# Two cross-attentions of a four-layer kernel: bias products on two engines, q laid out by another, masks by 64x64 tiles, other orders

## The edit

In the first cross-attention one of the four products by exp(bias), that of bank 0, goes from POOL to VectorE; `lay_out_q` (q copied four times, each with other heads set to zero) goes from POOL to ScalarE as four activations; the exponentials run in the order of banks 3, 1, 0, 2. `xn` and `doubled` have four buffers in place of eight. In the second cross-attention each mask product of 128x128 by 512 columns becomes two of 64x64 by 512, on four quadrants of the array; the quadrants off the diagonal need a copy of the masks with its partition halves swapped, which four DMA transfers in `mask_stage` make. That stage now runs behind the first cross-attention, ahead of the wide layers. In both, the lists of all engines are put in another order, with smaller lags.

```diff
+        ORDER = (3, 1, 0, 2)
...
-            xn = [sb(f"xn{u}", [P, P]) for u in range(8)]
-            doubled = [sb(f"doubled{u}", [P, P]) for u in range(8)]
+            xn = [sb(f"xn{u}", [P, P]) for u in range(4)]
+            doubled = [sb(f"doubled{u}", [P, P]) for u in range(4)]
...
+            def times_bias(q):
+                k = ORDER[2]
+                wait(dve, "exp_done", q, 4, 3)
+                dve.tensor_tensor(prob[q % 2][:, k, :, :], prob[q % 2][:, k, :, :],
+                                  ebias.unsqueeze(1).broadcast_to([P, 4, P]), ALU.mult).then_inc(s["biased_first"], 1)
...
                     if within(i - 5, NSEQ):
-                        divide(i - 5)
+                        add_gated(i - 5)
+                    if within(i - 4, NSEQ):
+                        divide(i - 4)
+                    if within(i - 6, NSEQ):
+                        z_moments(i - 6)
                     if within(i - 2, NSEQ):
                         row_max(i - 2, 0)
-                    if within(i - 7, NSEQ):
-                        z_moments(i - 7)
-                    if within(i - 5, NSEQ):
-                        take_output(i - 5)
+                    if within(i - 3, NSEQ):
+                        times_bias(i - 3)
                     if within(i - 1, NSEQ):
                         rotate(i - 1)
+                    if within(i - 4, NSEQ):
+                        take_output(i - 4)
                     if within(i - 2, NSEQ):
                         row_max(i - 2, 1)
                         shifts(i - 2)
-                    if within(i - 6, NSEQ):
-                        add_gated(i - 6)
                 else:
-                    if within(i - 5, NSEQ):
-                        take_output(i - 5)
-                    if within(i - 3, NSEQ):
-                        row_max(i - 3, 1)
-                        shifts(i - 3)
                     if within(i - 4, NSEQ):
                         divide(i - 4)
                     if within(i + 4, NSEQ):
                         moments(i + 4)
-                    if within(i - 7, NSEQ):
-                        z_moments(i - 7)
                     if within(i - 2, NSEQ):
                         row_max(i - 2, 0)
+                    if within(i - 4, NSEQ):
+                        take_output(i - 4)
+                    if within(i - 2, NSEQ):
+                        row_max(i - 2, 1)
+                        shifts(i - 2)
+                    if within(i - 4, NSEQ):
+                        z_moments(i - 4)
...
-            def lay_out_q(q):
-                u = q % 2
-                wait(pool, "rot_ready", q)
-                pool.tensor_tensor(qm[u][:, :, :], qk[u][:, 0, :].unsqueeze(1).broadcast_to([P, 4, P]),
-                                   hmask.unsqueeze(2).broadcast_to([P, 4, P]), ALU.mult).then_inc(s["q_ready"], 1)
-
-            def times_bias(q, k):
-                u = q % 2
-                wait(pool, "exp_done", q, 4, k + 1)
-                pool.tensor_tensor(prob[u][:, k, :, :], prob[u][:, k, :, :],
+            def times_bias(q, n):
+
+                k = ORDER[n]
+                wait(pool, "exp_done", q, 4, n + 1)
+                pool.tensor_tensor(prob[q % 2][:, k, :, :], prob[q % 2][:, k, :, :],
                                    ebias.unsqueeze(1).broadcast_to([P, 4, P]), ALU.mult).then_inc(s["biased"], 1)
 
             if first:
                 pool.wait_ge(g["tables_loaded"], g["tables_count"])
             for i in range(-4, NSEQ + TAIL):
                 if first:
-                    if within(i - 4, NSEQ):
-                        for k in range(1, 4):
-                            times_bias(i - 4, k)
-                    if within(i - 8, NSEQ) and (i - 8) % GROUP == GROUP - 1:
-                        z_group_moments((i - 8) // GROUP)
+                    if within(i - 2, NSEQ):
+                        add_turned(i - 2)
+                        first_norm(i - 2)
+                    if within(i - 7, NSEQ) and (i - 7) % GROUP == GROUP - 1:
+                        z_group_moments((i - 7) // GROUP)
                     if within(i + 4, NSEQ) and (i + 4) % GROUP == GROUP - 1:
                         group_moments((i + 4) // GROUP)
                     if within(i - 3, NSEQ):
                         times_bias(i - 3, 0)
-                    if within(i - 1, NSEQ):
-                        add_turned(i - 1)
-                        lay_out_q(i - 1)
-                    if within(i, NSEQ):
-                        first_norm(i)
+                        times_bias(i - 3, 1)
+                        times_bias(i - 3, 3)
...
+            def lay_out_q(q):
+                u = q % 2
+                wait(act, "rot_ready", q)
+                for v in range(4):
+                    last = act.activation(qm[u][:, v, :], qk[u][:, 0, :], ACT.Copy, scale=hmask[:, v:v + 1])
+                last.then_inc(s["q_ready"], 1)
...
                 if first:
+                    if within(i - 1, NSEQ):
+                        take_xT(i - 1)
+                    if within(i - 11, NSEQ):
+                        normal_output(i - 11)
                     if within(i - 3, NSEQ):
                         take_shiftT(i - 3)
-                    if within(i - 1, NSEQ):
-                        take_xT(i - 1)
+                    if within(i - 2, NSEQ):
+                        lay_out_q(i - 2)
                     if within(i - 3, NSEQ):
+                        exponential(i - 3, 3)
+                        exponential(i - 3, 1)
                         exponential(i - 3, 0)
-                    if within(i - 5, NSEQ):
-                        take_gate(i - 5)
+                    if within(i - 4, NSEQ):
+                        take_gate(i - 4)
                     if within(i - 3, NSEQ):
-                        exponential(i - 3, 1)
                         exponential(i - 3, 2)
                     if within(i, NSEQ):
                         normal_inputs(i)
-                    if within(i - 12, NSEQ):
-                        normal_output(i - 12)
-                    if within(i - 3, NSEQ):
-                        exponential(i - 3, 3)
                     if within(i - 1, NSEQ):
                         take_v(i - 1)
                 else:
-                    if within(i - 4, NSEQ):
-                        exponential(i - 4, 2)
-                        exponential(i - 4, 3)
-                    if within(i - 2, NSEQ):
-                        take_qk(i - 2)
-                        take_v(i - 2)
-                    if within(i - 1, NSEQ):
-                        normal_inputs(i - 1)
-                    if within(i - 3, NSEQ):
-                        take_shiftT(i - 3)
-                    if within(i - 1, NSEQ):
-                        take_xT(i - 1)
                     if within(i - 3, NSEQ):
                         exponential(i - 3, 0)
                         exponential(i - 3, 1)
-                    if within(i - 12, NSEQ):
-                        normal_output(i - 12)
+                        exponential(i - 3, 2)
+                        exponential(i - 3, 3)
+                    if within(i - 1, NSEQ):
+                        take_qk(i - 1)
+                        take_v(i - 1)
+                    if within(i, NSEQ):
+                        normal_inputs(i)
+                    if within(i - 10, NSEQ):
+                        normal_output(i - 10)
+                    if within(i - 2, NSEQ):
+                        take_shiftT(i - 2)
+                    if within(i, NSEQ):
+                        take_xT(i)
...
+            def half_of(i):
+                return slice(64 * i, 64 * i + 64)
+
+            def part_of(i):
+                return slice(32 * i, 32 * i + 32)
...
                     for b in range(2):
-                        pe.matmul(s_bank[:, 512 * b:512 * b + 512], identb, heads(g["neg_mask"][:, q, :]), start=True,
-                                  stop=False, skip_group_check=True)
+                        for i in range(2):
+                            src, dst = half_of(i), half_of((i + b) % 2)
+                            pe.matmul(s_bank[dst, 512 * b:512 * b + 512], identb[src, src],
+                                      heads(g["neg_mask"][b][src, q, :]), start=True, stop=False, skip_group_check=True)
...
                     for k in range(4):
-                        pe.matmul(q_bank[k][:, :], identb, heads(g["neg_maskT"][:, q, :]), start=True, stop=False,
-                                  skip_group_check=True)
+                        for i in range(2):
+                            src, dst = half_of(i), half_of((i + k) % 2)
+                            pe.matmul(q_bank[k][dst, :], identb[src, src], heads(g["neg_maskT"][k % 2][src, q, :]),
+                                      start=True, stop=False, skip_group_check=True)
...
                 if first:
-                    wait(pe, "biased", q, 4, 4)
+                    wait(pe, "biased_first", q)
```

(94 more changed lines are left out.)

2 lines of the change are left out of this document (1 added, 1 removed).

## The computation

```python
# the first (L0): rotary q and k, a bias that depends on the distance alone
scores = jnp.einsum('bhqd,bhkd->bhqk', q, k) * SCALE
scores = scores + _temporal_bias(L_q, L_kv)[None, None, :, :]
attn = jax.nn.softmax(scores, axis=-1)
...
gate = jax.nn.sigmoid(attended @ Wgate.T + b_gate)
output = gate * attended + (1.0 - gate) * residual
# the second (L1): a mask for each sequence
scores = jnp.einsum('bhqd,bhkd->bhqk', Q, K) / math.sqrt(DK)
scores = jnp.where(mask == 0, jnp.float32(-1000000000.0), scores)
attn = jax.nn.softmax(scores, axis=-1)
out = jnp.einsum('bhqk,bhkd->bhqd', attn, V)
```

## Baseline

| | |
|---|---|
| time, median of 3 runs | 1648.76 us (1644.0 to 1649.19) |
| profiled execution: its own time / its span | 1649.51 us / 1647.7 us |
| mean granted TensorE clock | 0.94 |
| busy PE / PE weight load / DVE / ACT / POOL | 1466.9 / 1048.7 / 1067.5 / 948.1 / 847.6 us |

### Its profile

The page is one execution under the profiler, slowest core; times in us unless marked ns, Lnnn a source line. Parts: engine busy times, 40 slices in busy tenths (PEclk is TensorE's granted clock), DMA queues, the critical chain, the costliest instruction groups (busy, mean ns, idle before and its releaser), DMA issues. The chain is left out here.

```text
span 1647.7 us, 39052 instructions
## 1 busy us (share of the span) xinstructions
PE 1466.9 (89%) x14838; PEld 1048.7 (64%) x14838; DVE 1067.5 (65%) x2467; ACT 948.1 (58%) x2451; POOL 847.6 (51%) x965
## 2 busy tenths in 40 slices
PE   4888888867999999697999999697899999969999
PEld 3666666644777776464677777464667767656676
DVE  3676666655888888574888888575355555535544
ACT  1444444426988988335889889432555656534433
POOL 4888888857888888114888888312001210000000
PEclk9999999978999999799999999898799999968999
DMA  8300000000000000000000000000000000000000
GB/s 219 90 2 2 2 2 2 2 1 1 4 5 5 4 5 8 4 1 1 1 7 5 5 5 5 7 1 1 2 2 2 3 2 2 2 1 7 13 13 19
DMA packets 35920, 19.13 MB, mean 12 GB/s; under 512 B 13037, under 2 KB 35106, under 8 KB 35746
## 3 DMA queue, kind: packets, MB, share of 16 engines
q1 hardware_dynamic: 35746, 16.77, 3.8%
HBM read 12.58 MB, written 2.10 MB: 9 GB/s over the span
## 5 line engine op out<-in xcount | busy, mean ns | idle before, releaser
L283 DVE TENSOR_REDUCE n_negmax<-n_s_bank 128x8 f32<-128x1024 f32 x128 | 156.1, 1219 | 126.8 <-PE n_s_bank L665 126.8
L1065 ACT ACTIVATE w_prob_l<-w_score_bank_l,w_bias_l,w_inv_norm_l 128x128 f32<-128x128 f32 x512 | 226.0, 470 | 6.8 <-DVE w_bias_l L935 6.7
L552 ACT ACTIVATE n_prob<-n_q_bank 128x512 f32<-128x512 f32 x256 | 141.1, 599 | 149.8 <-PE n_q_bank L693 149.8
L998 POOL TENSOR_TENSOR w_half_turn_l<-w_raw_l,w_rot_s_l 128x256 f32<-128x256 f32 x256 | 205.5, 833 | 30.6 <-ACT w_raw_l L1040 30.6
L1015 POOL TENSOR_TENSOR w_inv_norm_l<-w_clipped_l,minus_half 128x16 f32<-128x16 f32 x64 | 205.5, 3210 | 5.6 <-ACT w_prob_l L1065 0.3
L665 PE MATMUL n_s_bank<-n_qk,n_qm 32*128 32x128 f32 x2048 | 160.7, 299 | 18.8 <-POOL n_qm L457 18.1
L463 POOL TENSOR_TENSOR n_prob<-n_prob,consts_f 128x512 f32<-128x512 f32 x128 | 160.8, 1275 | 23.6 <-ACT n_prob L552 23.5
L665 PEld LDWEIGHTS n_s_bank<-n_qk,n_qm 32*128 32x128 f32 x2048 | 134.9, 200 | 57.9 <-issue 34.5
L1105 PE MATMUL w_qk_bank_l<-w_qkv,w_hT_l 128*128 128x512 f32 x256 | 126.0, 616 | 8.3 <-DVE w_rot_l L910 6.9
L931 DVE TENSOR_REDUCE w_negmax_l<-w_score_bank_l 128x8 f32<-128x1024 f32 x64 | 78.4, 1225 | 80.5 <-PE w_score_bank_l L1142 80.5
L394 POOL TENSOR_SCALAR n_var_eps<-n_mv 128x8 f32<-128x8 f32 (+1 forms) x16 | 3.2, 200 | 212.8 <-DVE n_mv L269 201.8
(11 more groups left out here) (203 smaller groups left out, 3582.8 us busy)
## 6 DMA issues: line engine op xcount, KB each, us to landing
x_all<-in_x SPq DMA_DIRECT2D x4, 512.0 KB, 7.4
ctx_all<-in_ctx SPq DMA_DIRECT2D x4, 512.0 KB, 7.4
mask<-in_mask SPq DMA_DIRECT2D x4, 512.0 KB
out<-x_all SPq DMA_DIRECT2D x8, 256.0 KB, 2.3
before<-z_all SPq DMA_DIRECT2D x16, 127.0 KB
w_qkv<-in_L_ffn_wqkv SPq DMA_DIRECT2D x2, 768.0 KB
e_w<-in_L_ffn_w SPq DMA_DIRECT2D x2, 512.0 KB
m_w<-in_L_ffn_w SPq DMA_DIRECT2D x2, 341.0 KB
```

The lines of the kernel that those rows point to most:

```text
L283: dve.tensor_reduce(negmax[q % 2][:, 8 * half:8 * half + 8], s_bank[:, :].rearrange("p (h k) -> p h k", h=8), AX.X, ALU.max, negate=True). ...
L552: act.activation(prob[u][:, k, :, :].rearrange("p v t -> p (v t)"), q_bank[k][:, :], ACT.Exp).then_inc(s["exp_done"], 1)
L998: last = pool.tensor_tensor(half(half_turn, t), half(raw, 1 - t), table, ALU.mult)
L1065: last = act.activation(prob[u][:, slot, :], score_bank[:, slot * P:(slot + 1) * P], ACT.Exp, scale=inv_norm[u][:, head:head + 1], bias=bi ...
```

## Measured

Change in run time: +0.57%.

The changed kernel is slower: 1655.61 us median (1648.9 to 1661.11, 18 runs) against 1645.12 us (1637.5 to 1654.29, 18 runs) for the kernel before, a ratio of 1.0057 with a 95% interval of 1.0039 to 1.0076, so about 9 us (10.5 us between the medians). The profiled execution took 1650.77 us (span 1649.0 us, mean granted clock 0.942).

The account below looks back on a forecast made before the run. POOL's list was taken to pace the first cross-attention, TensorE following and then setting the pace; TensorE was fully busy in the second. Sum: 1648.8 - 35 - 24 - 5 + 5 = 1590 us, range 1555 to 1630.

Parts of the forecast that it names:

- 35 in the first cross-attention: First cross-attention: each sequence falls from 10.5 to 9.4 us, 1.1 x 32 = 35 us saved.
- 29 in the second: Second cross-attention: 24 us saved by mask products on four quadrants, perhaps 5 us by shorter lags draining sooner.
- 5 for the masks' stage: Masks' stage: the four swaps, now in series, add about 5 us.
- POOL's list paces the first cross-attention: First cross-attention: POOL, busy 36.66 of 41 us, sets the pace, TensorE following closely; the change takes 2.3 us a sequence off POOL.
- The mean of 10.5 us: First cross-attention before: 304 score matmuls in 100 us, 32 a sequence, give 9.5 sequences, 10.5 us each.
- the 1.0 us a sequence for q: First cross-attention before: TensorE waits 9.9 us for POOL's q, about 1.0 us a sequence.
- VectorE's product would take 0.65 us: First cross-attention: VectorE's one product by the bias takes about 0.65 us, estimated from half of POOL's, and fits.
- 27.77 of 41 busy us: First cross-attention before: VectorE's busy time in the window, taken as leaving room for the product.
- TensorE would run at 9.4 us a sequence: First cross-attention: TensorE then sets the pace, 8.5 us of 10.5 busy; waits around v and the next inputs make it 9.4.
- 24 and 5 for the drain: Second cross-attention: cheaper masks save 24 us in all; shorter lags drain perhaps 5 us sooner.
- The 0.75 us a sequence: Second cross-attention: saving counted from 2.17 us of masks a sequence, halved at best, the rest lost to new waits.
- The other side: Both cross-attentions: smaller lags make loops latency-bound, 0.6 us more for each of 64 sequences, with swaps 1692 us; slower: 0.09.

## Review

### Why the prediction was wrong

The forecast was 59 us off the kernel before: 35 in the first cross-attention, 29 in the second, less 5 for the masks' stage. The two profiles show +14, -16.5 and +9.3 us, so some 49 of the 66 us by which it missed lie in the first cross-attention.

There lies the main cause of the measured 9 us more. The new lists tie VectorE and TensorE into a closed chain: first row maxima, product by the bias, rotation, second row maxima, shift (the negated maxima, cast and split for TensorE), its transposition, values, sums, scores, and the next first row maxima. Three VectorE instructions on that chain, the product and the shift's cast and difference, read SBUF alone, and they wait for the instruction that POOL is running: one of its products by the bias, or its sum of the rotated q and k. With POOL's three products cut to 4 of 128 columns VectorE's product took 0.68 us in place of 1.64 and the kernel 1625.8 us, 30 less than as changed; with the first cross-attention as before and all else changed it took 1635.4 us, 20 less.

What these three instructions took beyond their time alone (0.681 us for the product, 0.175 for each of the others), summed over the 32 sequences of one profiled execution, nearly orders the kernels:

| first cross-attention | beyond alone, us | kernel, us |
|---|---|---|
| POOL's products cut | 6 | 1625.8 |
| as in the kernel before, all else changed | 9 | 1635.4 |
| VectorE's product left out | 12 | 1642.7 |
| rotation ahead of the product | 27 | 1659.2 |
| all four products on POOL | 34 | 1659.1 |
| as changed | 35 | 1655.6 |

Not all of the 30 us need be this waiting, since POOL also comes earlier to its other work; but TensorE's own waits for POOL's products ahead of the values were only 4.3 us in the changed kernel's profile, and with the shorter waits the stretches at half clock change too.

Step by step:

- That POOL's list paces the first cross-attention and that the moments (the normalization factors, computed for four sequences at a time) would no longer stand ahead of q was right in part. Between VectorE's reciprocals, one a sequence, the kernel before takes about 8.9 us three times and then 14.4. The long one went away: 5.5 us in four sequences, some 44 us in 32. But in the three others POOL did not set the pace. The mean of 10.5 us that was taken for the pace mixed two kinds of sequence, and so did the 1.0 us a sequence for q: from 100 to 340 us there were five such waits, of up to 3.5 us.
- That VectorE's product would take 0.65 us and "fit" beside 27.77 of 41 busy us is the step that failed. With POOL's products cut it does take 0.68; beside them it took 1.64, and busy share was the wrong measure, because the instruction stands on a chain. The shortest sequence grew from about 8.9 us to 9.75: 28 us in 32.
- The same step overlooked that the chain has other such instructions. With all four products on POOL and none on VectorE, all else as changed, the kernel took 1659.1 us: in the round looked at, the shift's cast took 0.73 us beside POOL's products and its difference 0.65 beside POOL's sum of q and k, in place of 0.17 each, and TensorE waited 36.4 us for the shift in 240 against 11.1. With the product left out and POOL at three it took 1642.7, 13 less than as changed. So the product's new place is not by itself the loss; that the chain's instructions run beside POOL's is. Relief of POOL is worth something only as far as it takes POOL's work off that chain.
- That TensorE would run at 9.4 us a sequence left the clock out. By the profile's granted clock TensorE spends 17 of the 85 us of eight sequences at 1.2 GHz in place of 2.4 (before, 6.8 of the 41 us of four, in the long one); of eight sequences five take 10.3 to 12.1 us. Over the 9.75 us this is 0.9 us a sequence, 29 us in 32. The three terms, -44 + 28 + 29, split the difference of the mean gaps, 13 us in 32 sequences. They do not price the clock, since the long sequences that went held half clock too. From first to last reciprocal the stretch grew from 306.5 to 327.2 us (the first came 5.8 us sooner) and the time at half clock in it from 47.8 to 64.8 us; by an estimate, half of these added 17 us, the clock is at most 8.5 of the 20.7 us. Nor do longer waits alone lower it: with all four products on POOL TensorE waited longer for the shift, and the granted clock from 100 to 340 us was 0.94, against 0.89 as changed.
- The second cross-attention was mis-sized: 16.5 us gained, where 24 and 5 for the drain were predicted. The 0.75 us a sequence was meant net of new waits. By their starts the mask products became 0.76 us cheaper, but TensorE starts them three times 0.09 us later behind work on other tile shapes, and a sequence gained 0.49 us.
- The masks' stage cost 9.3 us net, not 5: the swaps run in series behind ScalarE, 9 us in which nothing else works.
- The other side was named as latency within an iteration at 0.6 us more for each of 64 sequences. Something of the kind came true for the first cross-attention (14 us in 32 sequences), though POOL's part in it was not named, and not for the second.

The Trainium skill, "SBUF — State Buffer", section "Who interferes with whom", says that a VectorE instruction with two SBUF inputs contends with a GpSimd instruction that reads SBUF, that a cast can, and that the ports they share are an exclusive lock. The runs agree: a product of 128x16 elements took 1.12 us and ended with POOL's, and a cast of 128x16 took 0.73 us where 0.17 is its time alone.

Three things stay open. Which of the moves within the lists closed the chain was not separated. Nor were q's layout on ScalarE, the order of the banks and the four buffers undone alone; in the changed kernel TensorE waits for ScalarE's q once, 1.8 us, which speaks against q. And what the chain would cost at full clock throughout was not tried, so the 28 and 29 us are read from the gaps, not measured apart.

### What to carry to other kernels

Before a piece of work goes from a loaded engine to one with idle time, follow the chain on which the receiver stands and read how long its instructions of that kind take while the donor works, not its busy share. Look at the rhythm of single sequences, not their mean: a loop of three short and one long sequence has two limits, and a change that cures one can lengthen the other. When a wait is removed, look where the next one opens; here, with VectorE's rotation moved ahead of its product, TensorE's waits in 240 us went from 18.1 us for the rotation and 11.1 for the shift to none and 26.1, and the kernel got no faster (1659.2 us).

### What the runs showed of the hardware

VectorE's product of 128x512 f32 with both operands in SBUF took 681 ns with POOL's products cut and 1639 ns beside them, and one of 128x16 took 1.12 us; POOL's products in turn rose from 1275 to 1350 ns on average. VectorE's products of the rotation, which read one operand from PSUM, took 0.41 to 0.43 us either way. The kernel before already shows the wait: its differences of 128x16 have a median of 177 ns and a maximum of 1186, the latter beside a POOL product. Four 64x64 bf16 matmuls on different quadrants ran side by side, 0.34 us to the next work where two of 128x128 took 0.52, and eight 0.56 where four took 0.96: a gain of a third to two fifths, not of a half, before the later start behind other tile shapes.
